# A first attention layer of the second pair in rounded products, low parts split tile by tile, and a last graph product with its high products first

**Profiler page.** The page is one execution under the profiler, slowest core; times in us unless marked ns, Lnnn a source line. Parts: engine busy times, 40 slices in busy tenths (PEclk is TensorE's granted clock), DMA queues, the critical chain, the costliest instruction groups (busy, mean ns, idle before and its releaser), DMA issues.

```text
span 259.7 us, 3923 instructions; the slowest of 8 cores (242.3 to 259.7 us)
## 1 busy us (share of the span) xinstructions
PE 245.1 (94%) x1426; PEld 219.3 (84%) x1426; DVE 162.3 (62%) x489; ACT 128.1 (49%) x310; POOL 18.0 (7%) x16
## 2 busy tenths in 40 slices
PE   7999999999989999999999999999998999989780
PEld 6688899999869999899999998998897887778450
DVE  0469567333466566556766879789775945746673
ACT  1677231104354334355355468638748566364754
POOL 0693000000250000000000000000000000000000
PEclk9988888888888888888888888889999999999998
DMA  6999500000000000004100000000000000005005
GB/s 155 352 274 278 167 0 4 0 0 0 4 0 0 3 0 0 3 1 131 33 0 0 3 0 1 4 0 0 3 0 0 0 4 0 0 1 164 0 0 162
DMA packets 6470, 11.33 MB, mean 44 GB/s; under 512 B 1202, under 2 KB 1842, under 8 KB 6452
## 3 DMA queue, kind: packets, MB, share of 16 engines
q1 hardware_dynamic: 6452, 11.09, 14.4%
HBM read 8.99 MB, written 2.10 MB: 43 GB/s over the span
## 4 chain that ended last, share of the span: by engine, by line
PE 88%; ACT 5%; DVE 3%; DMA 2%; issue 1%; SPq 0%; ACTq 0%
PE bank_p L442 27%; PE bank_g L442 15%; PE bank_p L670 5%; PE bank_g L670 5%; PE bank_y L631 5%; PE bank_u L680 3%; PE bank_u L681 3%; PE bank_y L621 3%; DMA att<-in_w_l 2%; PE bank_u L442 2%; PE bank_y L637 2%; PE bank_y L566 2%; PE bank_u L686 2%; PE bank_u L715 2%; PE bank_u L691 2%; PE bank_u L702 1%
## 5 line engine op out<-in xcount | busy, mean ns | idle before, releaser
L442 PE MATMUL bank_p<-xt_h,wg_h 128*128 128x256 f32 x64 | 19.9, 311 | 0.0
L442 PE MATMUL bank_g<-z_h 128*128 128x256 f32 x64 | 19.7, 308 | 0.0
L442 PE MATMUL bank_p<-xt_h,wg_l 128*128 128x256 f32 x64 | 19.5, 305 | 0.0
L442 PE MATMUL bank_p<-xt_l,wg_h 128*128 128x256 f32 x64 | 19.5, 305 | 0.0
L442 PE MATMUL bank_g<-z_l,z_h 128*128 128x256 f32 x64 | 19.5, 304 | 0.0
L442 PE MATMUL bank_g<-z_h,z_l 128*128 128x256 f32 x64 | 19.5, 304 | 0.0
L1128 DVE TENSOR_SCALAR att<-k_exp,ab 128x512 f32<-128x512 f32 x32 | 15.6, 541 | 5.3 <-ACT k_exp L865 5.1
L789 ACT ACTIVATE z_h<-bank_p 128x512 fp32r<-128x512 f32 x14 | 8.4, 597 | 20.6 <-PE bank_p L442 19.8
L680 PE MATMUL bank_u<-y_high,att_high 128*128 128x258 f32 x64 | 17.2, 302 | 0.6 <-ACT ut L882 0.6
L681 PE MATMUL bank_u<-y_low,att_high 128*128 128x258 f32 x64 | 17.0, 299 | 0.0
L957 DVE TENSOR_TENSOR z_l<-bank_p,z_h 128x512 fp32r<-128x512 f32 x14 | 9.6, 688 | 10.2 <-ACT z_h L789 10.0
(11 more groups left out here) (262 smaller groups left out, 692.3 us busy)
## 6 DMA issues: line engine op xcount, KB each, us to landing
xt_in<-in_xt SPq DMA_DIRECT2D x4, 256.0 KB, 7.4
att<-in_w_l SPq DMA_DIRECT2D x4, 256.0 KB, 7.0
x<-in_w_o SPq DMA_DIRECT2D x4, 256.0 KB, 6.4
wv_in<-in_w_v SPq DMA_DIRECT2D x4, 256.0 KB, 8.4
wg_stage<-in_w_g SPq DMA_DIRECT2D x4, 256.0 KB, 6.9
x<-in_xn SPq DMA_DIRECT2D x2, 512.0 KB, 8.4
x_late<-in_xn SPq DMA_DIRECT2D x2, 512.0 KB, 4.8
out<-x SPq DMA_DIRECT2D x4, 256.0 KB, 3.5
```

Source lines behind the costliest of these rows:

```text
L442: last = pe.matmul(outap, a, b, start=start and m == 0, stop=stop and m == n - 1)
```

**Starting point.**

| what | before |
|---|---|
| median of 3 runs | 261.89 us |
| profiled execution, its own time / span of its slowest core | 261.53 us / 259.7 us |
| TensorE (PE) busy | 245.1 us (94%) |
| VectorE (DVE) busy | 162.3 us (62%) |
| ScalarE (ACT) busy | 128.1 us (49%) |
| cores 0, 1, 4, 5: span, mean granted clock | 258.9 to 259.7 us, 0.873 to 0.878 |
| cores 2, 3, 6, 7: span, mean granted clock | 242.3 to 243.5 us, 0.989 to 0.996 |
| core 1, 20 to 165 us: granted clock | 0.81 |
| core 1, 170 to 175 / 175 to 180 / 180 to 230 us: granted clock | 0.81 / 0.95 / 1.00 |
| core 1, 160 to 210 us (50 us): PE / DVE busy | 47.97 / 40.19 us |
| chain that ended last, share | PE 88%, ACT 5%, DVE 3%, DMA 2% |

**Task.**

```python
def _L1_gnn_ref(x, wq, wk, wm, bm):          # layers 1 and 2 (here: attention layers 0 and 1)
    q = jnp.einsum('c,bcn->bn', wq, x)
    k = jnp.einsum('c,bcn->bn', wk, x)
    scores = q[:, None, :] + k[:, :, None]
    scores = jnp.where(scores > 0, scores, NEG_SLOPE * scores)
    att = jax.nn.softmax(scores, axis=-1)
    agg = jnp.einsum('bcn,bmn->bcm', x, att)
    out = jnp.einsum('oc,bcm->bom', wm, agg) + bm[None, :, None]
    return jax.nn.relu(out)
def _L3_gnn_ref(x, support, kernel, bias):
    return jnp.einsum('bnf,nm->bmf', x, support * kernel) + bias
x = _layernorm(x + _L0_gnn_ref(x, adj, ...), axis=-1)   # projections, two gram matrices, K @ v
x = _layernorm(x + _L1_gnn_ref(x, wq1, wk1, adj, bm1), axis=-1)
x = _layernorm(x + _L2_gnn_ref(x, wq2, wk2, adj, bm2), axis=-1)
x = _layernorm(x + _L3_gnn_ref(x, adj, adj, bias3), axis=-1)
```

**Modification.**

`PLAIN_U` loses the layer 0 entries of pair 1, so those two batch items go through the rounded branch of `apply`, `y` and their helpers, and stages `AH.1.0.*` and `AL.1.0.*` enter the lists. `XL` becomes one instruction for each tile of 128 rows, with a signal each. The last graph product issues the high products of both banks, then the low ones; the low products of `YA` and `YB` wait and run tile by tile. The lists are ordered anew, from the start.

```diff
-PLAIN_U = ((1, 0, 0), (1, 0, 1), (1, 1, 0), (1, 1, 1))
+PLAIN_U = ((1, 1, 0), (1, 1, 1))
 PLAIN_Y = ((1, 1, 0), (1, 1, 1))
     "PE": """
...
-    QK.0.1.1 KT.1.1 QT.0.1.1 YA.1.0.0 T.0.1.0 YB.1.0.0 KV.1.1 QK.1.0.0 U.0.1.1.0 QT.1.0.0 U.0.1.1.1 U.1.0.0.0 YA.1.0.1
-    T.0.1.1 YB.1.0.1 U.1.0.0.1 QK.1.0.1 T.1.0.0 QT.1.0.1 L3.0.0 U.1.0.1.0 YA.1.1.0 U.1.0.1.1 YB.1.1.0 T.1.0.1 QK.1.1.0
-    L3.0.1 QT.1.1.0 YA.1.1.1 YB.1.1.1 U.1.1.0.0 QK.1.1.1 QT.1.1.1 U.1.1.0.1 U.1.1.1.0 T.1.1.0 U.1.1.1.1 T.1.1.1 L3.1.0
-    L3.1.1
...
+    T.0.1.0 QT.0.1.1 YA.1.0.0 KV.1.1 YB.1.0.0 U.0.1.1.0 QK.1.0.0 QT.1.0.0 U.0.1.1.1 YA.1.0.1 U.1.0.0.0 YB.1.0.1
+    U.1.0.0.1 QK.1.0.1 T.0.1.1 T.1.0.0 QT.1.0.1 L3.0.0 YA.1.1.0 U.1.0.1.0 YB.1.1.0 U.1.0.1.1 QK.1.1.0 T.1.0.1 QT.1.1.0
+    L3.0.1 YA.1.1.1 YB.1.1.1 U.1.1.0.0 QK.1.1.1 QT.1.1.1 U.1.1.0.1 U.1.1.1.0 T.1.1.0 U.1.1.1.1 T.1.1.1 L3.1.0 L3.1.1
...
-        x_lo = Signal(sem("x_lo"), "DVE", ("XL",))
+        x_lo = Signal(sem("x_lo"), "DVE", ("XL",), 2)
...
-                if which == "YA":
-                    pe.wait_ge(x_lo.sem, x_lo.after(pair, ("XL", layer, h)))
-                for i in pair_of:
-                    b = yb[i % 2]
-                    for t in range(NT):
+                for t in range(NT):
+                    if which == "YA":
+                        pe.wait_ge(x_lo.sem, x_lo.after(pair, ("XL", layer, h), t + 1))
+                    for i in pair_of:
+                        b = yb[i % 2]
                         mm = pe.matmul(b.t[:, 0:YW], xl[pair][:, NT * h + t, i * P:(i + 1) * P], aq_h[:, t, m], start=False, stop=t == NT - 1)
-                    mm.then_inc(b.full, 1)
+                        if t == NT - 1:
+                            mm.then_inc(b.full, 1)
...
                             pe.matmul(b.t[:], a[:, t, mt * P:(mt + 1) * P], xh[pair][:, NT * h + t, :], start=False, stop=False)
-                    if mt == 0:
-                        pe.wait_ge(x_lo.sem, x_lo.after(pair, ("XL", 2, h)))
+                for mt, b in enumerate(u_banks(pair, h)):
                     for t in range(NT):
+                        if mt == 0:
+                            pe.wait_ge(x_lo.sem, x_lo.after(pair, ("XL", 2, h), t + 1))
                         mm = pe.matmul(b.t[:], a2_h[:, t, mt * P:(mt + 1) * P], xl[pair][:, NT * h + t, :], start=False, stop=t == NT - 1)
                     mm.then_inc(b.full, 1)
...
-                dve.wait_ge(x_hi.sem, x_hi.after(pair, ("XH", layer, h), 2))
-                t = slice(NT * h, NT * h + NT)
-                nc.vector.tensor_tensor(xl[pair][:, t, :], x[pair][:, t, :], f32(xh[pair][:, t, :]), sub).then_inc(x_lo.sem, 1)
+                for j in range(NT):
+                    dve.wait_ge(x_hi.sem, x_hi.after(pair, ("XH", layer, h), j + 1))
+                    t = NT * h + j
+                    nc.vector.tensor_tensor(xl[pair][:, t, :], x[pair][:, t, :], f32(xh[pair][:, t, :]), sub).then_inc(x_lo.sem, 1)
```

More of the change, by code:

```diff
@@ L28 @@
     ZL.0.0 ZL.0.1 ZL.0.2 ZL.0.3 WO.0.0 WO.0.1 WO.0.2 WO.0.3 GL.0.0 GL.0.1 RB.0.0 ZG.0.0 ZG.0.1 V.0.0 RB.0.1 GG.0.0
[L29 to L32, removed]
@@ L33 @@
-    QK.0.1.1 KT.1.1 QT.0.1.1 YA.1.0.0 T.0.1.0 YB.1.0.0 KV.1.1 QK.1.0.0 U.0.1.1.0 QT.1.0.0 U.0.1.1.1 U.1.0.0.0 YA.1.0.1
-    T.0.1.1 YB.1.0.1 U.1.0.0.1 QK.1.0.1 T.1.0.0 QT.1.0.1 L3.0.0 U.1.0.1.0 YA.1.1.0 U.1.0.1.1 YB.1.1.0 T.1.0.1 QK.1.1.0
-    L3.0.1 QT.1.1.0 YA.1.1.1 YB.1.1.1 U.1.1.0.0 QK.1.1.1 QT.1.1.1 U.1.1.0.1 U.1.1.1.0 T.1.1.0 U.1.1.1.1 T.1.1.1 L3.1.0
-    L3.1.1
+    V.0.1 ZG.0.2 ZG.0.3 HB.0.0 V.0.2 V.0.3 GG.0.1 KT.0.0 HB.0.1 KV.0.0 ZL.1.0 ZL.1.1 YA.0.0.0 ZG.1.0 GL.1.0 KT.0.1
+    ZG.1.1 RB.1.0 YB.0.0.0 KV.0.1 ZL.1.2 QK.0.0.0 ZL.1.3 QT.0.0.0 GG.1.0 V.1.0 YA.0.0.1 U.0.0.0.0 HB.1.0 YB.0.0.1
@@ new lines @@
+    U.0.0.0.1 V.1.1 QK.0.0.1 KT.1.0 GL.1.1 T.0.0.0 ZG.1.2 QT.0.0.1 KV.1.0 ZG.1.3 YA.0.1.0 U.0.0.1.0 YB.0.1.0 U.0.0.1.1
+    RB.1.1 QK.0.1.0 GG.1.1 T.0.0.1 QT.0.1.0 HB.1.1 V.1.2 V.1.3 YA.0.1.1 U.0.1.0.0 YB.0.1.1 U.0.1.0.1 KT.1.1 QK.0.1.1
+    T.0.1.0 QT.0.1.1 YA.1.0.0 KV.1.1 YB.1.0.0 U.0.1.1.0 QK.1.0.0 QT.1.0.0 U.0.1.1.1 YA.1.0.1 U.1.0.0.0 YB.1.0.1
+    U.1.0.0.1 QK.1.0.1 T.0.1.1 T.1.0.0 QT.1.0.1 L3.0.0 YA.1.1.0 U.1.0.1.0 YB.1.1.0 U.1.0.1.1 QK.1.1.0 T.1.0.1 QT.1.1.0
+    L3.0.1 YA.1.1.1 YB.1.1.1 U.1.1.0.0 QK.1.1.1 QT.1.1.1 U.1.1.0.1 U.1.1.1.0 T.1.1.0 U.1.1.1.1 T.1.1.1 L3.1.0 L3.1.1
@@ L37 @@
     """,
     "ACT": """
[L39 to L48, removed]
@@ L49 @@
-    QK.1.1.1 TB.1.1.1 L3.0.1 UE.1.1.0.1 UE.1.1.1.0 STA.1.1.0 UE.1.1.1.1 XH.1.2.0 STA.1.1.1 XH.1.2.1 L3.1.0 L3.1.1
+    XT.0.0 WL.0.0 XT.0.1 WL.0.1 XT.0.2 WL.0.2 WL.0.3 XT.0.3 WS.0.0 WS.0.1 WS.0.2 ZL.0.1 WS.0.3 ZL.0.3 ZL.0.2 ZL.0.0
+    SM.0.0 WG.0.0 WO.0.0 WO.0.1 WG.0.1 WG.0.2 WO.0.2 GL.0.0 WG.0.3 WO.0.3 ZG.0.0 GL.0.1 ZG.0.1 V.0.0 V.0.1 ZG.0.2
+    HB.0.0 ZG.0.3 HE.0.0 V.0.2 V.0.3 XT.1.0 KT.0.0 XT.1.1 HB.0.1 XT.1.2 XT.1.3 KV.0.0 HE.0.1 XH.0.0.0 ZL.1.0 YA.0.0.0
+    ZL.1.1 KT.0.1 GL.1.0 ZG.1.0 ZG.1.1 YB.0.0.0 KV.0.1 XH.0.0.1 QK.0.0.0 ZL.1.2 TB.0.0.0 AH.0.0.0.0 AH.0.0.0.1 V.1.0
@@ new lines @@
+    ZL.1.3 YA.0.0.1 UE.0.0.0.0 HB.1.0 YB.0.0.1 HE.1.0 UE.0.0.0.1 V.1.1 KT.1.0 QK.0.0.1 STA.0.0.0 TB.0.0.1 XH.0.1.0
+    AH.0.0.1.0 AH.0.0.1.1 KV.1.0 ZG.1.2 YA.0.1.0 UE.0.0.1.0 ZG.1.3 YB.0.1.0 GL.1.1 XH.1.0.0 UE.0.0.1.1 QK.0.1.0 HB.1.1
+    TB.0.1.0 STA.0.0.1 AH.0.1.0.0 XH.0.1.1 AH.0.1.0.1 HE.1.1 YA.0.1.1 V.1.3 UE.0.1.0.0 V.1.2 YB.0.1.1 UE.0.1.0.1
+    KT.1.1 QK.0.1.1 TB.0.1.1 YA.1.0.0 AH.0.1.1.0 AH.0.1.1.1 STA.0.1.0 YB.1.0.0 KV.1.1 UE.0.1.1.0 QK.1.0.0 TB.1.0.0
+    XH.1.0.1 AH.1.0.0.0 AH.1.0.0.1 YA.1.0.1 XH.0.2.0 UE.1.0.0.0 YB.1.0.1 UE.0.1.1.1 UE.1.0.0.1 QK.1.0.1 TB.1.0.1
@@ L50 @@
+    STA.1.0.0 AH.1.0.1.0 AH.1.0.1.1 YA.1.1.0 STA.0.1.1 UE.1.0.1.0 YB.1.1.0 XH.0.2.1 UE.1.0.1.1 QK.1.1.0 STA.1.0.1
+    TB.1.1.0 YA.1.1.1 L3.0.0 YB.1.1.1 L3.0.1 UE.1.1.0.0 QK.1.1.1 TB.1.1.1 UE.1.1.0.1 UE.1.1.1.0 STA.1.1.0 UE.1.1.1.1
+    XH.1.2.0 STA.1.1.1 XH.1.2.1 L3.1.0 L3.1.1
     """,
     "DVE": """
-    WL.0.0 WL.0.1 WL.0.2 WL.0.3 WS.0.0 WS.0.1 WS.0.2 WS.0.3 ZL.0.0 ZL.0.2 ZL.0.3 ZL.0.1 SM.0.0 SM.0.1 WO.0.0 WG.0.0
-    WG.0.1 WO.0.1 GL.0.0 WG.0.2 WG.0.3 RB.0.0 GL.0.1 WO.0.2 WO.0.3 ZG.0.0 ZG.0.1 RB.0.1 PD.0.0 GG.0.0 V.0.0 V.0.1
@@ L54 @@
[L54 to L63, removed]
@@ L64 @@
-    RC.1.1.0.0 QK.1.1.1 AV.1.1.1.0 AV.1.1.1.1 RC.1.1.0.1 L3N.0.0 L3N.0.1 RC.1.1.1.0 STA.1.1.0 RC.1.1.1.1 NRM.1.1.0
-    STA.1.1.1 XL.1.2.0 NRM.1.1.1 XL.1.2.1 L3.1.0 L3.1.1 L3N.1.0 L3N.1.1
+    WL.0.0 WL.0.1 WL.0.2 WL.0.3 WS.0.0 WS.0.1 WS.0.2 ZL.0.1 ZL.0.3 WS.0.3 ZL.0.0 ZL.0.2 SM.0.0 SM.0.1 WO.0.0 WG.0.0
+    WO.0.1 WG.0.1 PD.0.0 GL.0.0 WG.0.2 WG.0.3 RB.0.0 GL.0.1 WO.0.2 WO.0.3 ZG.0.0 ZG.0.1 RB.0.1 V.0.0 V.0.1 GG.0.0
+    ZG.0.2 HB.0.0 ZG.0.3 EG.0.0 V.0.3 GG.0.1 KT.0.0 HB.0.1 V.0.2 KV.0.0 KVN.0.0 XL.0.0.0 ZL.1.0 EG.0.1 ZL.1.1 YA.0.0.0
@@ new lines @@
+    GL.1.0 KT.0.1 ZG.1.0 RB.1.0 ZG.1.1 KV.0.1 YB.0.0.0 KVN.0.1 QK.0.0.0 ZL.1.2 AV.0.0.0.0 XL.0.0.1 AL.0.0.0.0
+    AV.0.0.0.1 GG.1.0 AL.0.0.0.1 YA.0.0.1 V.1.0 RC.0.0.0.0 ZL.1.3 HB.1.0 YB.0.0.1 EG.1.0 RC.0.0.0.1 KT.1.0 V.1.1
+    QK.0.0.1 STA.0.0.0 GL.1.1 AV.0.0.1.0 NRM.0.0.0 XL.0.1.0 AV.0.0.1.1 KV.1.0 AL.0.0.1.0 AL.0.0.1.1 YA.0.1.0
+    RC.0.0.1.0 ZG.1.2 KVN.1.0 YB.0.1.0 ZG.1.3 XL.1.0.0 QK.0.1.0 RC.0.0.1.1 RB.1.1 GG.1.1 STA.0.0.1 AV.0.1.0.0
+    AV.0.1.0.1 NRM.0.0.1 HB.1.1 XL.0.1.1 AL.0.1.0.0 AL.0.1.0.1 PD.1.0 YA.0.1.1 V.1.3 RC.0.1.0.0 EG.1.1 YB.0.1.1
@@ new lines @@
+    RC.0.1.0.1 V.1.2 QK.0.1.1 KT.1.1 STA.0.1.0 AV.0.1.1.0 AV.0.1.1.1 YA.1.0.0 AL.0.1.1.0 AL.0.1.1.1 KV.1.1 YB.1.0.0
+    RC.0.1.1.0 QK.1.0.0 NRM.0.1.0 KVN.1.1 AV.1.0.0.0 XL.1.0.1 AV.1.0.0.1 AL.1.0.0.0 AL.1.0.0.1 RC.0.1.1.1 YA.1.0.1
+    RC.1.0.0.0 XL.0.2.0 YB.1.0.1 RC.1.0.0.1 QK.1.0.1 STA.0.1.1 STA.1.0.0 AV.1.0.1.0 NRM.1.0.0 AV.1.0.1.1 AL.1.0.1.0
+    AL.1.0.1.1 YA.1.1.0 RC.1.0.1.0 NRM.0.1.1 L3.0.0 XL.0.2.1 YB.1.1.0 RC.1.0.1.1 QK.1.1.0 STA.1.0.1 NRM.1.0.1
+    AV.1.1.0.0 YA.1.1.1 L3.0.1 AV.1.1.0.1 YB.1.1.1 RC.1.1.0.0 QK.1.1.1 L3N.0.1 AV.1.1.1.0 RC.1.1.0.1 AV.1.1.1.1
@@ L66 @@
+    L3N.0.0 RC.1.1.1.0 STA.1.1.0 RC.1.1.1.1 NRM.1.1.0 STA.1.1.1 XL.1.2.0 NRM.1.1.1 XL.1.2.1 L3.1.0 L3.1.1 L3N.1.0
+    L3N.1.1
     """,
```

**Outcome.** Run time went down by 0.57%.

| what | before | after |
|---|---|---|
| median of 21 runs each | 262.54 us | 261.15 us |
| ratio after / before, 95% interval | | 0.9943 (0.9919 to 0.9967) |
| profiled execution, its own time / span of its slowest core | 261.53 / 259.7 us | 261.29 / 259.5 us |
| PE / DVE / ACT busy | 245.1 / 162.3 / 128.1 us | 242.2 / 169.4 / 131.3 us |
| a core at granted clock 0.87 (0.81 until about 175 us) | 258.9 to 259.7 us | 256.7 to 259.5 us |

The ratio is worth 1.5 us, between 0.9 and 2.1 us: the gain is real, and small.

What follows compares the result with a forecast made beforehand. The prediction took TensorE to bound the kernel where the change acts, until the last layer norm. Its terms, -2.1 - 0.6 + 0.8 = -1.9 us, gave 260.0 us, with a range from 257.2 to 262.9 us.

Steps and rivals of the forecast that it cites:

- TensorE bounds the kernel: From 160 to 210 us: TensorE busy 47.97 of 50 us, so time off its products shortens the end.
- Four halves of products at 0.53 us less each, 2.1 us: Attention layer halves going from plain, 3.48 us, to rounded, 2.95 us: 2.1 us less on TensorE.
- 0.6 us off the tail: Tail: about half of VectorE's 1.23 us two-tile low split stays behind the last high tile, 0.6 us off the end.
- 0.8 us of new waits: TensorE waiting for VectorE's extra low splits, about 8 us more work, and ScalarE's four high splits: 0.8 us added.
- Nothing for the tiled split outside the tail: First last product: low wait falls as much as in the tail, but statistics chain ends last; nothing counted.
- The clock as the way to the slower side: Clock 0.81 past 175 us, with VectorE's waits: twenty microseconds more cost about 3 us, 263.0 us; slower by over 0.2%: 0.23.

**Why the prediction came out right, and which terms it had wrong.**

The change made the kernel faster by a ratio of 0.9943 (0.9919 to 0.9967), 1.5 us. The forecast was 260.0 us from 261.89, 1.9 us less, with a range that holds the 261.15 measured. The sign and the size were right; two of the four terms were not, the waits and the tiles outside the tail, and where they can be told apart, at a clock of 0.99, they offset each other in part.

- **TensorE bounds the kernel.** Right: the chain of waits of the changed kernel is still 80% TensorE's, though ScalarE's part doubled to 10%.
- **Four halves of products at 0.53 us less each, 2.1 us.** Right, a little large: halves of 3.48 us became 2.88 to 3.07 us. With the new lists, the rounded products shortened the second part of the kernel, from pair 0's last attention scores to the last transposes, by 1.9 us (from 70.78 to 68.87 us) against the same lists with plain products.
- **0.6 us off the tail.** Right mechanism, 0.45 us measured (7.74 to 7.29 us from the last transposes to the first statistics of the last norm). Half of the split's time was taken for what stays behind the last high tile; two tile instructions took 1.29 us where one took 1.23, and the last of them ended 0.8 us behind the last high tile, not 0.6 (in one piece 1.3 us). With the low split put back whole and all else of the change left in, the 7.74 us came back. The new order of the last graph product gave nothing, as forecast.
- **"0.8 us of new waits" for the extra splits.** This is the term that was mis-sized, and put down to the wrong cause. On the cores that set the time, TensorE's waits in the second part of the kernel grew from 3.9 us to between 4.9 and 5.2 us. The splits did not make them: with the new lists alone, all products and splits as before, the same waits were already at 5.3 us, against 4.0 us, at a granted clock of 0.99, and adding the rounded products left them at 5.3 us. What grew is the waiting for the score factors, from 1.3 to 2.4 us, which the new order has ScalarE deliver later. All in all the new lists cost 2.3 us by themselves at that clock, 1.2 us of it there (the ratio of whole executions, 1.0046, from 1.0015 to 1.0077, shows 1.1 us, as more cores of the kernel before had a clock near 0.97). Yet the splits need room in the lists: in the old lists, with the splits right behind the attention values, the rounded products made the kernel slower by 1.0255 (1.0194 to 1.0316), as TensorE stood 9.4 us in listed waits where it had 4.1. VectorE did not become the engine that TensorE waits for in that part of the changed kernel: it was busy for 44.5 of the 50 us from 160 to 210 us, not 48.
- **Nothing for the tiled split outside the tail.** Missed. VectorE had stood idle for both high tiles ahead of such a split, 1.32 us at 76 us and 0.76 us at 127 us, and with tiles 0.80 and 0.24 us. At a clock of 0.99, with the new lists, two products were waiting 0.32 us each for a low part that VectorE finishes a little later; with tiles they wait no more, and that and smaller places like it were worth another 1.35 us up to the last transposes: with the low split whole the cores took 243.0 us, with tiles 241.2 us, tail included.
- **The clock as the way to the slower side.** It did not happen: the granted clock rose from 0.81 to 1.00 between 175 and 177 us in both kernels. Its price was put too high: before the change, 123.7 us at 0.81 did the work of 110.1 us at 1.00, so twenty microseconds more at 0.81 would have cost 2.2 us and not 3.

The main cause: rounded products take 1.9 us less of TensorE and the tail 0.45 us less, and the new order of the lists takes back 1.1 to 1.2 us of that in waits. This is what the cores at 0.81 until about 175 us show, which set the time. From a fixed product at 49 us on to the first statistics of the last norm they needed 201.7 us before and 200.3 us after, 1.4 us less, where these terms give 1.1 to 1.3 us. The single steps were measured at a clock of 0.99: lists that cost 2.3 us, products that give 1.9 us, a split by tiles that gives 1.8 us; together 1.4 us by the stretches and 1.6 to 1.8 us by the spans. Of the 2.3 us, 1.1 us fall ahead of pair 0's last attention scores, and with the tiles they are gone again. At 0.81 only the whole change was measured: there the first part, up to pair 0's last attention scores, grew by 0.54 us, which is four transposes that the new lists moved into it and nothing else, so lists and tiles together cost nothing in it; what each did there is not shown.

The Trainium skill, page "FP8 and Floating Point Precision", section "TensorE Precision Notes", has true float32 as four passes through the array. The traces come near it: the same eight products of 258 columns took 3.48 us plain and, as 24 rounded instructions of 0.12 us, 2.88 us. One product is thus 0.44 us plain and 0.36 us rounded; four passes of 0.12 us would be 0.48 us, an estimate from the page's count, and the measured 0.44 us is a little less.

**What to carry to other kernels.**

Cheaper products on the bounding engine are worth their price difference only when the work that feeds them fits between the other engines' stages: products cheaper by 1.9 us were a loss of 5.5 us or more in lists that had no room. Cut an elementwise split at the grain at which its input arrives, also where it is not on the chain of waits; it gives back idle time ahead of it on an engine that is late a few microseconds on. Compare at equal clock: with the change but plain products, the ratio of whole executions was 0.9965, while at equal clock that kernel took 0.3 to 0.9 us longer than the one before. And when a change comes with a new order of all work, measure the order alone: here it was the largest cost.

**What the runs showed of the hardware that was not expected.**

The granted clock is not one thing for the chip. In the profiled execution before, cores 0, 1, 4 and 5 had 0.81 from 20 to 175 us and cores 2, 3, 6 and 7 had 1.00, under the same work; on the two chips of the experiments most cores had a mean of 0.97 to 0.99, and the kernel before took 247.35 and 247.05 us there. The Trainium skill, page "TensorE: Matmul & The Clock Gate", Part 1, tells of a peak-current limit that takes a whole die to 13/16 of the clock. The level, 0.81, agrees; that it takes a whole die does not, as two cores of the same die ran on at 1.00 here.

A long wait can cost more than itself. With rounded products in the old lists, one core's TensorE stood 2.66 us for the normalised x until 198.43 us, and its clock then fell to 0.50 of full speed (1.2 GHz); windows of core 4, with PE's busy time first and PEclk behind the engines:
```profile
195.00:198.00 3.00, 0.77 (x7) 0.56 (x5) 1.40 (x2) 1.53 (x4) 0.00 (x0) 1.00 0.00 0
198.00:200.00 2.00, 1.57 (x6) 1.35 (x7) 1.97 (x8) 1.11 (x3) 0.00 (x0) 0.88 0.00 0
200.00:202.00 2.00, 2.00 (x9) 1.75 (x8) 0.72 (x6) 0.84 (x2) 0.00 (x0) 0.50 0.00 0
202.00:204.00 2.00, 2.00 (x15) 2.00 (x15) 0.00 (x0) 1.87 (x8) 0.00 (x0) 0.76 0.00 0
```
All eight cores of this execution had the same wait, 2.64 to 2.67 us. Two kept their clock at 1.00; the other six fell to 0.50 for some 3 us behind it. Four of the six had no other loss of clock before the tail, and from pair 0's last attention scores to the last transposes they took 76.8 to 77.2 us where the two took 75.5 us: the dip cost 1.4 to 1.7 us on top of the wait. Core 4, shown above, and core 5 also stood at 0.81 and below from 225 us on and took 78.4 us. Why two cores were spared is open.
